# Tile 0's split of cumulated A on VectorE, and GpSimd's per-tile work cut into one operation per step

## The chip, the cores and the metric

The kernel runs on all 8 cores of one Trainium2 chip; each core computes one sequence of the batch of eight. The metric is the device time of the slowest core in microseconds. Before the change the median of 3 runs is 1566.21 us (1560.85 to 1567.87). The engines are named as in the profile: PE is the matrix engine TensorE, PEld its weight load, DVE is VectorE, ACT is ScalarE, POOL is GpSimd and SP is SyncE, which here only issues transfers. An engine works through its own instructions in order; between engines only semaphores order the work.

## The reference, cut to what matters

```python
x = x + 0.5 * ffn(layernorm(x))          # three blocks of two linear layers, quantised weights
x = x + mixer(layernorm(x))              # the stage that is changed
x = x + 0.5 * ffn(layernorm(x))

# mixer: 2048 tokens, width 1024, inner width 2048, 32 heads of 64, state 128
zxbcdt = u @ W_in
dt  = softplus(zxbcdt[..., -32:] + dt_bias);  A = -exp(A_log)
xBC = silu(causal_dwconv(xBC, conv_w, conv_b))       # 4 taps, 18 blocks of 128 channels
y   = ssd(x * dt, A * dt, B, C)          # cumsum of A*dt in a chunk, exp of its differences,
                                         # state carried from chunk to chunk, zero at first
y   = layernorm(y * silu(z)) @ W_out
```

## The kernel before, in words

Everything stays transposed: channels on the partitions, tokens along the free axis, four tiles of 512 tokens. The program is written by hand in one function per engine (`pe_mixer`, `dve_mixer`, `act_mixer`, `pool_mixer`, `sp_mixer`), and the order in these functions is the order in which each engine works. Nothing else schedules it.

Per tile the mixer projects one block for dt ("dt"), 18 blocks through the convolution ("in", `pe_proj`, 8 matmuls each) and 16 blocks for the gate ("z"). A block of the convolution goes round the engines: PE projects it into one of four rotating banks; ACT copies it to `pre` (`act_pre`); POOL copies three columns in front of it from the last tile and saves its own last three in `hal` (`pool_conv`, the "halo copies"); PE convolves it with four diagonal matrices (`pe_conv`, 4 matmuls) as soon as the first halo copy is done; ACT makes tanh and a biased copy of it (`act_conv`); DVE multiplies them to the silu (`dve_silu`); PE transposes it (`pe_xp`); DVE scales the transpose by dt into `xdt` (`dve_xdt`). Each bank is used again four units later, once its reader is done.

The dt path: ACT makes |x| and relu (`act_dt_raw`) and exp and ln of them (`act_dt`); POOL adds them, multiplies by -A into `dta` and splits dt into three bf16 parts in `dsp` (`pool_dt`); DVE cumulates (`dve_scan`, 4 instructions, into `acum`); ACT takes exp of it (`act_expa`, which must read `acum` before it is altered); POOL splits the cumulated A into three bf16 parts in `arhs`, sends them to DRAM for the rows that the decay matmuls need, and spreads the chunk ends into `ende` (`pool_acum`, then `pool_elhs` when that transfer has landed). `pe_tok` transposes these for a tile, and `act_dg` takes the chunk decays from it.

Tile 0 has no predecessor under which to hide, so its work stands alone ("the first tile's stage", t = -1 in the code): dt, two convolution blocks, z 0 to 7, then `pe_tok`, then a loop of 16 steps j = 0 to 15. A step is one projection (block 2+j), one convolution (block 1+j) and one transpose. In between stand layer norms 6 and 7 of the residual stream (tiles 2 and 3; `pe_ln` on PE, `act_ln_sq` and `act_ln_r` on ACT, `dve_ln_mid`, `dve_ln_scale`, `dve_ln_shift` on DVE) and the last residual of the feed-forward (`dve_hook_half`, `dve_cast`). Then the states of tile 0 are made with the other z blocks: `dve_xdec`, `pe_state`, and per block of 512 columns a chain of `act_sbc` (bf16 copy of the state), `pool_sgm` (state times decay) and `dve_sadd` (plus the new part). After that loops of 16 steps follow per tile ("first half": decays, projections of the next tile, and the same POOL work for the tile after it), each with a second half (states, z blocks, output blocks, with `pool_out` storing and loading on POOL's queue).

ACT's functions come from tables: silu, tanh and ln are in different ones, exp is available beside tanh and beside ln.

Of the kernel before, what the change touches and what calls it, by code (L numbers as in the profile page):

```python
# [12 lines left out]
OP = AluOpType  # L13
# [26 lines left out]
def build_program():  # L40
# [690 lines left out]
    def pe_mixer(e):  # L731
# [405 lines left out]

    def dve_tok(e, t):
# [126 lines left out]
    def dve_mixer(e):  # L1265
# [5 lines left out]
        e.memset(ap=expa[:], constant=0.0)  # L1271
        for q in range(4):
# [3 lines left out]
        e.memset(ap=state[:], constant=0.0)  # L1276
        dve_tok(e, 0)
        dve_gmask(e, 0)
        dve_ln_mid(e, 6)
        for j in range(16):  # L1280
# [4 lines left out]
            if 1 <= j < 3:  # L1285
                dve_ln_scale(e, 6, j - 1)
            if 3 <= j < 5:
                dve_ln_shift(e, 6, j - 3)
            if 5 <= j < 7:
                dve_hook_half(e, 0, 3, j - 5)  # L1290
            if j == 7:
                dve_cast(e, 7)
            if j == 9:
                dve_ln_mid(e, 7)
            if 11 <= j < 13:
                dve_ln_scale(e, 7, j - 11)
            if 13 <= j < 15:
                dve_ln_shift(e, 7, j - 13)
            if 9 <= j < 13:
                dve_scan(e, 1, j - 9)  # L1300
        dve_silu(e, 0, 17)
        for t in range(-1, 4):
            n = t + 1
            if t >= 0:
                units = loop1_units(t)
                for j in range(16):
# [10 lines left out]
                    if n < 3 and 9 <= j < 13:  # L1317
                        dve_scan(e, n + 1, j - 9)
# [217 lines left out]
    def act_dg(e, t):  # L1536
        e.wait_ge(s["tokmm"], t + 1)
        if t >= 2:
            e.wait_ge(s["xdec"], 4 * (t - 1))
            e.wait_ge(s["sgm"], 16 * (t - 1))  # L1540
# [53 lines left out]
    def act_mixer(e):  # L1594
# [18 lines left out]
        act_ln_r(e, 6)  # L1613
        for j in range(16):
# [3 lines left out]
            if j == 8:  # L1618
                act_ln_sq(e, 7)
            if j == 10:  # L1620
                act_ln_r(e, 7)
            if j == 14:
# [104 lines left out]
    def pool_dt(e, t, part, U):  # L1727

        e.wait_ge(s["halo"], 2 * U + 2)
        if part == 0:  # L1730
            e.wait_ge(s["dtx"], 2 * t + 2)
            e.wait_ge(s["dtrd"], 2 * t + 2)
            e.tensor_tensor(out=dtr[:], in0=dtr[:], in1=dta[:], op=OP.add).then_inc(s["dtf"], 1)
            e.wait_ge(s["dtf"], t + 1)
# [3 lines left out]
        elif part == 1:  # L1738
# [3 lines left out]
            e.wait_ge(s["sdp"], 5 * t + 1)  # L1742
            e.tensor_tensor(out=dtr[0:96, :], in0=dtr[0:96, :], in1=dsp[0:96, :],
                            op=OP.subtract).then_inc(s["sdp"], 1)
            e.wait_ge(s["sdp"], 5 * t + 2)
        else:
# [3 lines left out]
            e.wait_ge(s["sdp"], 5 * t + 4)  # L1750
            e.tensor_tensor(out=dsp[64:96, :], in0=dtr[64:96, :], in1=dsp[64:96, :],
# [3 lines left out]
    def pool_acum(e, t, part, U):  # L1755
# [3 lines left out]
        if part == 0:  # L1759
            e.wait_ge(s["scan"], 4 * t + 4)  # L1760
            e.wait_ge(s["expa"], t + 1)
# [424 lines left out]
```

## Time and profile before

| | before |
|---|---|
| median of 3 runs | 1566.21 us |
| the profiled execution | 1552.96 us |
| its span on the slowest core (core 3) | 1551.1 us |
| PE busy | 1402.9 us, 90% of the span |
| DVE, ACT, POOL busy | 62%, 52%, 27% |
| mixer, first tile's stage | about 513 to 643 us |
| mixer, rest | about 643 to 1190 us |
| mean granted TensorE clock, both dies | 0.969 and 0.968 of full |

PE is the engine that is nearly always busy, so what counts is where PE waits, and where it runs at the lower of its two clocks after it has waited. The profile gives both: the idle time before an instruction with the releaser in square brackets, and the granted clock of a stretch. A line that names POOL or DVE busy says by itself nothing of the time.

### The profile page before, as it was taken

The numbers are of one execution on the slowest core, as the hardware profiler recorded it, in microseconds if no ns is written. First come the engines' busy times: TensorE is split into PE (matmuls) and PEld (weight loads), VectorE is DVE, ScalarE is ACT, GpSimd is POOL, SyncE is SP. The second block draws the span as 40 slices with busy tenths as digits, with TensorE's granted clock in tenths as the row PEclk, the third lists the DMA queues.
The fourth block names the chain that finished last, engine by engine and source line by source line (L and its number), as shares of the span: only waits on it lengthen the run. The fifth ranks groups of instructions, "written<-read, shape, count | busy, mean of one in ns | idle before, by whom it ended". The sixth has DMA issues, their size and how long they took to land.

```text
span 1551.1 us, 24909 instructions; the slowest of 8 cores (1546.6 to 1551.1 us)
## 1 busy us (share of the span) xinstructions
PE 1402.9 (90%) x7267; PEld 629.6 (41%) x7267; DVE 959.8 (62%) x1230; ACT 812.6 (52%) x1164; POOL 422.9 (27%) x563
## 2 busy tenths in 40 slices
PE   2588899999888786999999999999889899999997
PEld 0233344443444333444444444444334344444443
DVE  4766656666796556568536863786567654534556
ACT  3355445544554556577437743764453664554552
POOL 0011111211222364536724672355343000000000
PEclk9799999999999988899999999999999999999999
DMA  9766486578743635333553454345705201400055
GB/s 266 230 147 170 99 172 134 146 193 212 235 163 104 182 112 137 89 100 105 150 163 100 111 156 158 103 119 163 224 20 183 78 0 55 136 1 1 1 167 186
DMA packets 89896, 204.45 MB, mean 132 GB/s; under 512 B 12404, under 2 KB 21912, under 8 KB 87800
## 3 DMA queue, kind: packets, MB, share of 16 engines
q1 hardware_dynamic: 73976, 148.99, 33.4%
q0 software_dynamic: 14336, 52.21, 13.0%
q10 hardware_dynamic: 1456, 1.67, 0.5%
q8 instruction: 66, 1.08, 0.3%
q14 instruction: 62, 0.51, 0.1%
HBM read 171.99 MB, written 53.87 MB: 146 GB/s over the span
## 4 chain that ended last, share of the span: by engine, by line
PE 74%; DVE 8%; issue 7%; ACT 5%; DMA 3%; POOL 2%; DVEq 0%; SPq 0%; ACTq 0%; POOLq 0%
PE ps L499 36%; PE ps L573 13%; PE ps L725 7%; PE ps L584 3%; PE ps L695 2%; DMA xh<-xin 1%; PE ps L646 1%; ACT ybuf L1397 1%; PE ps L647 1%; PE ps L431 1%; PE ps L411 1%; PE ps L417 1%; PE ps L452 1%; DVE hb L839 1%; DMA wi<-winb 1%
## 5 line engine op out<-in xcount | busy, mean ns | idle before, releaser
L499 PE MATMUL ps<-hb,wbuf 128*128 128x512 bf16 x1536 | 355.6, 390 | 20.5 <-DVE hb L839 10.8
L499 PE MATMUL ps<-ybuf,wbuf 128*128 128x512 bf16 x1536 | 343.7, 381 | 11.6 <-DVE hb L964 3.5
L573 PE MATMUL ps<-hb,wi 128*128 128x512 bf16 x1120 | 266.3, 386 | 11.5 <-DMA wi<-winb 7.2
L499 PEld LDWEIGHTS ps<-hb,wbuf 128*128 128x128 bf16 x1536 | 150.0, 100 | 218.4 <-issue 54.4
L499 PEld LDWEIGHTS ps<-ybuf,wbuf 128*128 128x128 bf16 x1536 | 149.1, 98 | 198.1 <-issue 24.2
L1380 ACT ACTIVATE ybuf<-ps,bc_sb 128x512 bf16<-128x512 f32 x192 | 128.5, 682 | 170.0 <-PE ps L499 169.8
L964 DVE SCALAR_TENSOR_TENSOR hb<-ps,bc_sb,hb 128x512 bf16<-128x512 f32 x192 | 140.1, 748 | 91.9 <-PE ps L499 91.7
L573 PEld LDWEIGHTS ps<-hb,wi 128*128 128x128 bf16 x1120 | 109.1, 99 | 146.5 <-issue 26.1
L1397 ACT ACTIVATE ybuf<-ybuf,lnb_sb,lnw_sb 128x512 bf16<-128x512 bf16 x192 | 138.5, 801 | 0.3
L916 DVE TENSOR_TENSOR sqb<-ybuf 128x2048 bf16<-128x2048 bf16 x48 | 57.8, 1222 | 123.4 <-ACT ybuf L1380 123.4
L1693 POOL DMA_DIRECT2D wdq<-wbuf x48 | 27.2, 567 | 331.2 <-DVE wbuf L883 203.5
L725 PE MATMUL ps<-yb,wo 128*128 128x512 bf16 x512 | 114.9, 379 | 0.0
L1677 POOL DMA_DIRECT2D out<-xh x10 | 7.9, 790 | 367.1 <-DVE xh L972 341.5
L1508 ACT ACTIVATE zs<-ps 128x512 bf16<-128x512 f32 x64 | 37.1, 596 | 101.1 <-PE ps L573 100.9
L1790 POOL TENSOR_TENSOR zs<-yb 128x512 bf16<-128x512 bf16 x64 | 80.3, 1256 | 26.5 <-DVE yb L1221 24.4
L584 PE MATMUL ps<-pre,cd 128*128 128x512 bf16 x288 | 74.7, 386 | 12.1 <-POOL pre L1722 10.2
L1809 POOL TENSOR_TENSOR state<-state,dgt 128x512 f32<-128x512 f32 x64 | 81.5, 1305 | 11.3 <-ACT sbf L1591 10.9
L1171 DVE SCALAR_TENSOR_TENSOR xf<-th,xb 128x512 bf16<-128x512 f32 x64 | 46.9, 734 | 54.8 <-ACT xb L1501 52.5
L1491 ACT CAST pre<-ps 128x512 bf16<-128x512 f32 x72 | 42.1, 585 | 69.9 <-PE ps L573 60.2
L1722 POOL COPY pre<-hal 128x3 bf16<-128x3 bf16 x72 | 26.7, 371 | 180.9 <-ACT pre L1491 180.1
L1397 ACT ACT_TABLE_LOAD x24 | 30.8, 1283 | 85.8 <-DVE ybuf L954 85.8
L1558 ACT ACTIVATE eb<-ps 128x512 bf16<-128x512 f32 x128 | 69.9, 600 | 10.1 <-PE ps L647 9.7
(186 smaller groups left out, 1977.8 us busy)
## 6 DMA issues: line engine op xcount, KB each, us to landing
wi<-winb SPq DMA_DIRECT2D x140, 256.0 KB, 3.2
qi<-wqt SPq DMA_DIRECT2D x32, 512.0 KB, 8.7
xh<-xin SPq DMA_DIRECT2D x16, 1024.0 KB, 11.2
wo<-woutb SPq DMA_DIRECT2D x64, 256.0 KB, 3.7
wdq<-wbuf POOLq DMA_DIRECT2D x48, 256.0 KB, 6.9
wbuf<-wdq SPq DMA_DIRECT2D x48, 256.0 KB, 6.5
out<-xh POOLq DMA_DIRECT2D x10, 1024.0 KB, 6.7
cd<-cdgb SPq DMA_DIRECT2D x72, 128.0 KB, 2.1
```

The source lines that it names most:

```text
L499: mm = e.matmul(out=bank(G % 3), lhsT=wtile(call, w, dc)[:, och * 128:och * 128 + 128], rhs=hchunk(dc, t) if which == 1 else ychunk(n, dc) ...
L573: mm = e.matmul(out=ubank(u), lhsT=wslot(u)[:, dc * 128:(dc + 1) * 128], rhs=hchunk(dc, t), start=dc == 0, stop=dc == 7)
L584: mm = e.matmul(out=ubank(("cv", t, u)), lhsT=dslot(U)[:, i * 128:(i + 1) * 128], rhs=pslot(U)[:, 1 + i:513 + i], start=i == 0, stop=i == 3)
L725: mm = e.matmul(out=ubank(u), lhsT=wohalf(i)[:, j % 8 * 128:(j % 8 + 1) * 128], rhs=yb[:, j * 512:(j + 1) * 512], start=j == 0, stop=j == 15)
L916: e.tensor_tensor(out=sqb[:, h * 2048:(h + 1) * 2048], in0=yhalf(N, h), in1=yhalf(N, h), op=OP.mult).then_inc(s["ysq"], 1)
L964: e.scalar_tensor_tensor(out=hchunk(och, t), in0=bank(G % 3), scalar=bc_sb[:, w * 8 + och:w * 8 + och + 1], in1=hchunk(och, t), op0=OP.add ...
L1171: e.scalar_tensor_tensor(out=conv_dst(t, u), in0=half(th, U), scalar=1.0, in1=half(xb, U), op0=OP.add, op1=OP.mult).then_inc(s["csil"], 1)
L1380: e.activation(out=ychunk(n, och), in_=bank(G % 3), func=AF.Identity, bias=bc_sb[:, w * 8 + och:w * 8 + och + 1], scale=1.0).then_inc(s["y ...
L1397: e.activation(out=ychunk(n, dc), in_=ychunk(n, dc), func=AF.Gelu, bias=lnb_sb[:, c:c + 1], scale=lnw_sb[:, c:c + 1]).then_inc(s["g"], 1)
L1558: e.activation(out=eb[:, (k % 2) * 1024 + hh * 512:(k % 2) * 1024 + hh * 512 + 512], in_=bank(4 + hh), func=AF.Exp).then_inc(s["expe"], 1)
L1790: e.tensor_tensor(out=zslot(t, j), in0=y, in1=y, op=OP.mult).then_inc(s["ysqz"], 1)
L1809: e.tensor_tensor(out=st, in0=st, in1=dgt[:, d0:d0 + 8].unsqueeze(2).to_broadcast([128, 8, 64]), op=OP.mult).then_inc(s["sgm"], 1)
```

## The change

1. The split of tile 0's cumulated A moves from POOL to DVE (`dve_acum0`, six instructions behind the first two silus). POOL keeps the transfer (`pool_asp`). The memset of the state moves ahead of the scans.
2. Tile 0's `act_expa` stands behind z block 3 and not 5. Layer norm 6 moves into the loop of steps: `act_ln_sq` behind `act_dt(1)`, `pe_ln` and `dve_ln_mid` and `act_ln_r` to step 1. Layer norm 7 goes one step later, the feed-forward's last residual too; tile 1's scans move from steps 9 to 12 to steps 3 and 4, and `act_expa(1)` from step 14 to 7.
3. `pool_dt` has six parts and `pool_acum` five where they had three and two. They stand behind the halo copies of one step each: dt in steps 1 to 6, the split in steps 8 to 12 (before: 4 to 6, and 14 and 15). In the later tiles dt stands in steps 7 to 12, the first part of the split in step 15 and the other four behind the second half's state work. The scans of these tiles go one step later.
4. The four multiplications of the zero state by a decay are dropped for tile 0 (`pool_sgm(0, 0)`), and the counts that others wait for with them.

```diff
@@ pe_mixer
-        pe_ln(e, 6)
         for j in range(16):
...
-            if j == 9:
-                pe_ln(e, 7)
+            if j in (1, 10):
+                pe_ln(e, 6 + j // 10)
@@ new on DVE
+    def dve_acum0(e):
+        ar = third(arhs, 0)
+        e.wait_ge(s["scan"], 4)
+        e.tensor_copy(out=ar[0:96, :], in_=acum[0:96, :]).then_inc(s["spa"], 1)
+        e.wait_ge(s["expa"], 1)
+        e.wait_ge(s["spa"], 1)
+        e.tensor_tensor(out=acum[0:96, :], in0=acum[0:96, :], in1=ar[0:96, :],
+                        op=OP.subtract).then_inc(s["spa"], 1)
+        e.wait_ge(s["spa"], 2)
+        e.tensor_copy(out=ar[32:64, :], in_=acum[32:64, :]).then_inc(s["spa"], 1)
+        e.tensor_copy(out=ar[64:96, :], in_=acum[64:96, :]).then_inc(s["spa"], 1)
+        e.wait_ge(s["spa"], 4)
+        e.tensor_tensor(out=ar[64:96, :], in0=acum[64:96, :], in1=ar[64:96, :],
+                        op=OP.subtract).then_inc(s["spa"], 1)
...
@@ dve_sadd
-            e.wait_ge(s["sgm"], k + 1)
+            if k >= 4:
+                e.wait_ge(s["sgm"], k - 3)
+            else:
+                e.wait_ge(s["sbc"], k + 1)
@@ act_mixer
-        for j in range(2, 6):
+        for j in range(2, 4):
             act_zsil(e, 0, j)
         act_expa(e, 0)
-        act_ln_sq(e, 6)
-        for j in range(6, 8):
+        for j in range(4, 8):
             act_zsil(e, 0, j)
...
         act_dt(e, 1)
-        act_ln_r(e, 6)
+        act_ln_sq(e, 6)
@@ pool_mixer
-        pool_acum(e, 0, 0, 1)
-        pool_acum(e, 0, 1, 1)
+        pool_asp(e, 0)
         pool_elhs(e, 0)
         for j in range(16):
             pool_conv(e, 0, 2 + j)
-            if 4 <= j < 7:
-                pool_dt(e, 1, j - 4, 2 + j)
-            if j >= 14:
-                pool_acum(e, 1, j - 14, 2 + j)
+            if 1 <= j < 7:
+                pool_dt(e, 1, j - 1, 2 + j)
+            if 8 <= j < 13:
+                pool_acum(e, 1, j - 8, 2 + j)
...
-                    pool_sgm(e, n, q)
+                    if n or q:
+                        pool_sgm(e, n, q)
                     if t >= 0 and q:
                         pool_out(e, t, q - 1)
+                if 0 <= t and n < 3:
+                    e.wait_ge(s["sgm"], 16 * n + 12)
+                    for part in range(1, 5):
+                        pool_acum(e, n + 1, part, n * 18 + 17)
```

How this moves instructions, at the places where it matters. First ACT between the z blocks and the first steps of tile 0; `zs` is a z block, `expa` the exp of the cumulated A, `lsq` and `v_sb` layer norm 6, `dgt` the chunk decays, `dta` and `dtr` tile 1's dt, `pre` a block on its way to the convolution. Before:

```order
132 L1508 ACTIVATE zs<-ps 128x512 x4
133 L1533 ACTIVATE expa<-acum 32x512
134 L1359 ACTIVATE lsq<-hb 128x2048 x2
135 L1508 ACTIVATE zs<-ps 128x512 x2
136 L1543 ACTIVATE dgt<-ps 128x256
137 L1550 COPY btm<-ps 128x512
138 L1517 ACTIVATE dta<-ps,dtb_sb 128x512
139 L1519 ACTIVATE dtr<-ps,dtb_sb 128x512
140 L1524 ACTIVATE dta<-dta 128x512
141 L1526 ACTIVATE dta<-dta 128x512
142 L1364 ACTIVATE v_sb<-mu_sb 128x512
```

And now:

```order
133 L1552 ACTIVATE expa<-acum 32x512
134 L1527 ACTIVATE zs<-ps 128x512 x4
135 L1562 ACTIVATE dgt<-ps 128x256
136 L1569 COPY btm<-ps 128x512
137 L1536 ACTIVATE dta<-ps,dtb_sb 128x512
138 L1538 ACTIVATE dtr<-ps,dtb_sb 128x512
139 L1543 ACTIVATE dta<-dta 128x512
140 L1545 ACTIVATE dta<-dta 128x512
141 L1378 ACTIVATE lsq<-hb 128x2048 x2
142 L1510 CAST pre<-ps 128x512 x2
143 L1518 ACTIVATE th<-ps,cbh 128x512
144 L1520 ACTIVATE xb<-ps,cbh 128x512
```

The squares of layer norm 6 stood ahead of the last two z blocks and now stand directly ahead of the first `pre` of the loop; the rest of that layer norm follows behind the first tanh.

Next POOL in the steps in which it works on tile 1's dt (`dtr`, `dta`, `dsp`) between the halo copies (`pre<-hal`, `hal<-pre`). Before:

```order
130 L1733 TENSOR_TENSOR dtr<-dtr,dta 128x512
131 L1735 TENSOR_SCALAR dta<-dtr,nega 128x512
132 L1722 COPY pre<-hal 128x3
133 L1724 COPY hal<-pre 128x3
134 L1741 CAST dsp<-dtr 96x512
135 L1743 TENSOR_TENSOR dtr<-dtr,dsp 96x512
136 L1722 COPY pre<-hal 128x3
137 L1724 COPY hal<-pre 128x3
138 L1747 CAST dsp<-dtr 32x512
139 L1749 CAST dsp<-dtr 32x512
140 L1751 TENSOR_TENSOR dsp<-dtr,dsp 32x512
```

And now:

```order
118 L1751 TENSOR_TENSOR dtr<-dtr,dta 128x512
119 L1740 COPY pre<-hal 128x3
120 L1742 COPY hal<-pre 128x3
121 L1754 TENSOR_SCALAR dta<-dtr,nega 128x512
122 L1740 COPY pre<-hal 128x3
123 L1742 COPY hal<-pre 128x3
124 L1760 CAST dsp<-dtr 96x512
125 L1740 COPY pre<-hal 128x3
126 L1742 COPY hal<-pre 128x3
127 L1763 TENSOR_TENSOR dtr<-dtr,dsp 96x512
```

Each pair of halo copies now has at most one full operation, or two small casts, ahead of it.

## Rows read from the trace of the kernel before

**Rows 1.** Busy time by stretch: PE, PEld, DVE, ACT, POOL, granted clock, DMA share, GB/s.

```profile
531.00:545.00 14.00, 8.01 (x50) 3.94 (x49) 1.81 (x3) 10.62 (x11) 5.30 (x7) 0.76 1.02 266
...
738.00:799.00 61.00, 61.00 (x298) 27.84 (x297) 29.71 (x36) 19.55 (x31) 35.46 (x38) 1.00 0.59 177
```

**Rows 2.** Waits, 505 to 645 us: who waited for whom, total us, times, longest.

```profile
PE ps L584 <- POOL pre L1722: 7.4, 3, 3.5
...
PE ps L597 <- POOL ende L1781: 6.0, 1, 6.0
```

**Rows 3.** Timeline of PE, DVE and ACT, 523 to 548 us: start, length, what, idle before.

```profile
523.92 10.52 PE L573 MATMUL ps<-hb,wi 128*128 128x512 bf16 x48 [0.31 <-ACT zs L1508]
...
528.69 1.09 DVE L1171 SCALAR_TENSOR_TENSOR cfm<-th,xb 128x512 bf16<-128x512 f32 x1
...
531.70 1.28 ACT L1533 ACT_TABLE_LOAD   x1
...
533.53 3.69 ACT L1359 ACTIVATE lsq<-hb 128x2048 bf16<-128x2048 bf16 x2
...
545.02 0.69 ACT L1517 ACTIVATE dta<-ps,dtb_sb 128x512 f32<-128x512 f32 x1 [1.70 <-PE ps L573]
...
546.89 0.63 ACT L1526 ACTIVATE dta<-dta 128x512 f32<-128x512 f32 x1
```

**Rows 4.** Chain that ended last: projections of steps 3, 4, 6 and 9.

```profile
555.28 1.73 PE ps L573 x8
...
558.10 1.73 PE ps L573 x8
...
564.09 1.74 PE ps L573 x8
...
579.55 1.73 PE ps L573 x8
```

**Rows 5.** Timeline of DVE and POOL, 560 to 577 us.

```profile
560.77 1.23 DVE L839 TENSOR_TENSOR hb<-hb,nmr_sb 128x2048 bf16<-128x2048 bf16 x1
...
563.41 1.69 DVE L839 TENSOR_TENSOR hb<-hb,nmr_sb 128x2048 bf16<-128x2048 bf16 x1
...
566.73 2.32 POOL L1722 COPY pre<-hal 128x3 bf16<-128x3 bf16 x1 [0.19 <-ACT pre L1491]
...
571.67 0.19 POOL L1722 COPY pre<-hal 128x3 bf16<-128x3 bf16 x1 [0.19 <-POOL dtr L1743]
```

**Rows 6.** Groups of DVE, 505 to 645 us: count, busy us, mean ns, idle before.

```profile
L1171 DVE SCALAR_TENSOR_TENSOR xf<-th,xb 128x512 bf16<-128x512 f32 x16 | 11.7, 729 | 24.1 <-ACT xb L1501 24.1
...
L1181 DVE TENSOR_TENSOR xdt<-ps,dtt 128x512 bf16<-128x512 bf16 x16 | 10.8, 684 | 0.0
...
L972 DVE SCALAR_TENSOR_TENSOR xh<-hb,xh 128x2048 f32<-128x2048 bf16 x4 | 9.0, 2266 | 0.0
...
L813 DVE CAST hb<-xh 128x2048 bf16<-128x2048 f32 x4 | 4.7, 1222 | 0.0
L1134 DVE TENSOR_TENSOR_SCAN acum<-onesf_sb,dta 128x128 f32<-128x128 f32 x8 | 4.4, 580 | 4.3 <-POOL dta L1735 4.3
```

**Rows 7.** Timeline of PE: projections of steps 12 and 14.

```profile
594.07 2.32 PE L573 MATMUL ps<-hb,wi 128*128 128x512 bf16 x8 [2.62 <-DMA wi<-winb]
...
602.03 1.89 PE L573 MATMUL ps<-hb,wi 128*128 128x512 bf16 x8 [0.28 <-DVE xdt L1181]
```

**Rows 8.** Timeline of DVE: the two products of tile 0's states, and a later one.

```profile
616.63 6.18 DVE L1238 TENSOR_TENSOR xdec<-xdt,dgt 128x2048 bf16<-128x2048 bf16 x2 [0.17 <-DVE xdt L1181]
...
625.12 2.38 DVE L1238 TENSOR_TENSOR xdec<-xdt,dgt 128x2048 bf16<-128x2048 bf16 x1
```

**Rows 9.** Waits of PE, 645 to 1180 us.

```profile
PE ps L679 <- DVE yts L1212: 3.5, 2, 2.1
PE ps L584 <- POOL pre L1722: 2.7, 2, 1.6
```

**Rows 10.** Timeline of POOL in the first second half.

```profile
777.64 0.54 POOL L1838 DMA_DIRECT2D out<-xr  x1 [4.15 <-DVE xr L1262]
```

More of the change, by code:

```diff
@@ L1136, in dve_scan @@
                              op0=OP.mult, op1=OP.add).then_inc(s["scan"], 1)
+    def dve_acum0(e):
[12 more added lines that the diff above has]
+                        op=OP.subtract).then_inc(s["spa"], 1)
+        e.wait_ge(s["spa"], 5)
+        e.tensor_copy(out=ende[0:96, :].rearrange("p (q l) -> p q l", q=4),
+                      in_=ar[0:96, :].rearrange("p (q l) -> p q l", q=4)[:, :, 127:128]
+                      .to_broadcast([96, 4, 128])).then_inc(s["spa"], 1)
     def dve_tok(e, t):
@@ L1271, in dve_mixer @@
         e.memset(ap=expa[:], constant=0.0)
+        e.memset(ap=state[:], constant=0.0)
         for q in range(4):
@@ L1284, in dve_mixer @@
                 dve_xdt(e, 0, j - 3)
[L1285 to L1291, printed above, removed]
-                dve_cast(e, 7)
[L1293 to L1300, printed above, removed]
+            if j in (1, 10):
+                dve_ln_mid(e, 6 + j // 10)
+            if j in (2, 3, 12, 13):
+                dve_ln_scale(e, 6 + j // 12, j % 10 - 2)
+            if j in (4, 5, 14, 15):
+                dve_ln_shift(e, 6 + j // 14, j % 10 - 4)
+            if 6 <= j < 8:
+                dve_hook_half(e, 0, 3, j - 6)
+            if j == 8:
+                dve_cast(e, 7)
+            if j in (3, 4):
+                for q in range(2 * j - 6, 2 * j - 4):
+                    dve_scan(e, 1, q)
         dve_silu(e, 0, 17)
@@ L1617, in act_mixer @@
                 act_conv(e, 0, 1 + j)
[L1618 removed]
+            if j == 9:
                 act_ln_sq(e, 7)
[L1620 to L1622 removed]
+            if j in (1, 11):
+                act_ln_r(e, 6 + j // 11)
+            if j == 7:
                 act_expa(e, 1)
@@ L1733, in pool_dt @@
             e.tensor_tensor(out=dtr[:], in0=dtr[:], in1=dta[:], op=OP.add).then_inc(s["dtf"], 1)
+        elif part == 1:
             e.wait_ge(s["dtf"], t + 1)
@@ L1737, in pool_dt @@
             e.wait_ge(s["adt"], t + 1)
-        elif part == 1:
+        elif part == 2:
             if t:
@@ L1742, in pool_dt @@
             e.wait_ge(s["sdp"], 5 * t + 1)
+        elif part == 3:
             e.tensor_tensor(out=dtr[0:96, :], in0=dtr[0:96, :], in1=dsp[0:96, :],
@@ L1745, in pool_dt @@
             e.wait_ge(s["sdp"], 5 * t + 2)
-        else:
+        elif part == 4:
             e.tensor_copy(out=dsp[32:64, :], in_=dtr[32:64, :]).then_inc(s["sdp"], 1)
@@ L1766, in pool_acum @@
             e.wait_ge(s["spa"], 6 * t + 1)
+        elif part == 1:
+            e.wait_ge(s["expa"], t + 1)
             e.tensor_tensor(out=acum[0:96, :], in0=acum[0:96, :], in1=ar[0:96, :],
@@ L1784, in pool_acum, with pool_asp @@
             e.wait_ge(s["spa"], 6 * t + 6)
+    def pool_asp(e, t):
+        e.wait_ge(s["spa"], 6 * t + 5)
+        e.dma_start(out=asp_d[t], in_=third(arhs, t)[0:96, :]).then_inc(s["asp%d" % (t % 2)], 16)
     def pool_ysq(e, t, j):
@@ L1844, in pool_mixer @@
         pool_conv(e, 0, 1)
-        for part in range(3):
+        for part in range(6):
             pool_dt(e, 0, part, 1)
-        pool_acum(e, 0, 0, 1)
-        pool_acum(e, 0, 1, 1)
+        pool_asp(e, 0)
         pool_elhs(e, 0)
```

24 lines of the change are left out of this document (12 added, 12 removed).

## The prediction

> **What bounds the kernel now.** I read the busy shares by stretch first. In the second halves of the mixer PE is busy all the time, 61.00 of 61 us [rows 1]; there only less matmul work would help, and the change removes none. In the first tile's stage it is not: of 531 to 545 us PE works 8.01 of 14 us, at a mean clock of 0.76 [rows 1]. So the change is judged by PE's waits in that stage. The table of waits names the releasers that it touches: the split on POOL (6.0 us, once) and the halo copies on POOL (7.4 us in three waits, the longest 3.5) [rows 2]. The timelines say what stands in front of each. A wait costs PE more than its length: behind the 6.0 us the clock of the stretch is the lower level for some microseconds, which is why its mean is 0.76.
>
> I take three dates on PE and ask what shifts each: the projection of step 4 at 558.10 [rows 4], that of step 14 at 602.03 [rows 7], and the start of DVE's first state product at 616.63 [rows 8].
>
> **Up to step 4: 6.0 us won and given back.** The last z block ends at 523.92 + 10.52 = 534.44 [rows 3]. DVE's six instructions start behind the second silu, at 528.69 + 1.09 = 529.8 [rows 3]. No row shows such a cast or subtraction on DVE. Below, each could take what a quarter of the long cast takes, 1222 / 4 = 0.3 us; above, the 0.73 us of a two-input operation of 512 columns [rows 6]. Six of them are 1.8 to 4.4 us, and I take 3.2 (two near the upper value, four near the lower, and the waits between). They end at 533, before the z blocks do; only at the upper end would PE wait, and then no more than some tenths. So the 6.0 us and the half-clock stretch behind them (about 1.3 us) go.
>
> What is late next is ACT. Behind the last z block (its silu ends at about 535.1) now stand, in one queue: a table load 1.28; the chunk decays and the copy of B, together about 1.0; tile 1's dt, 545.02 to 546.89 + 0.63, so 2.50; and the squares of layer norm 6, 3.69 [rows 3]. Before, the squares ran while PE waited for POOL anyway. The sum is 8.5, so the first `pre` of the loop starts at 543.6, and the convolution of step 1 can start at about 544.5. PE has three projections of 1.73 to do and is through with them at 540.5: it waits 4 us, and runs at the lower level behind that (1.5 us). Its layer norm 6 ends at about 550.5 instead of 548.3. Then comes a chain that PE cannot shorten, since `act_ln_r(6)` stands ahead of the third `pre`, with tanh before and after it: tanh's load, two DVE operations of 0.7, ln's load and two functions (2.6), `pre` 0.6, tanh's load again and two functions (2.6). It ends at about 558.2, and the projection of step 4 needs that bank. So I expect step 4 at 558.1 to 559: nothing is won up to here. Two table loads are added, 2.6 us of ACT by the row of 1.28.
>
> By the Trainium skill (ScalarE: Activation LUTs, What ACT_TABLE_LOAD costs) each switch takes about 2.66 us with the drain. The trace does not agree: from the start of a load at 531.70 to the start of the squares at 533.53 are 1.83 us [rows 3], in which the load of 1.28 and a whole exp fit; no drain is left over. By the page the two loads would cost 5.3 us instead of 2.6, and the time would come out 2.7 us later.
>
> **Steps 4 to 9.** From step 6 to step 9 take 579.55 - 564.09 = 15.46 us where three steps at the rate of 558.10 - 555.28 = 2.82 take 8.46 [rows 4]. The 7.0 us are POOL's: two long operations stood ahead of a halo copy, which then met DVE's residual and took 2.32 us where it takes 0.19 [rows 5]. PE waited 3.4 us and then ran at the lower level. With one operation ahead of each pair of copies that pile is gone: 2.82 us hold one operation of up to 2.1 us.
>
> But now DVE sets these steps. A step has a silu and a product (729 and 684 ns, 1.2 to 1.4 us), and steps 6 and 7 have a residual of 2266 ns, step 8 two casts of 1222 ns: 3.5 to 3.6 us for each of the three steps, 0.7 over the rate, 2.1 us in all. Steps 3 and 4 get two scans each (420 to 580 ns apiece, the mean in the rows is 580) beside half a layer norm: 0.4 us over the rate each [rows 6]. Given back: 2.9 us. Net: -4.1 us.
>
> **Steps 9 to 14.** Before, step 12 waited 2.62 us for its weights, which stand in the transfer queue behind two stores of 1 MB, and from step 12 to 14 went 7.96 us, 2.3 over the rate, for the table loads of layer norm 7 [rows 7]. Total 4.9. The stores, the loads and the layer norm all stay, moved by one step against each other: the weights were just issued 9 us ahead, and I expect 4.2 us. Net: -0.7 us.
>
> **Step 15 and the states.** The longest wait, 3.5 us [rows 2], is the convolution of step 15 behind the split of tile 1. It goes; late next is DVE, which has the last shift of layer norm 7 now in step 15 (0.6 over the rate). Net: -2.9 us. The first state product on DVE takes 6.18 / 2 = 3.09 us beside POOL's four multiplications of the zero state and 2.38 alone [rows 8]: -0.7 us, since PE waits for it. The four multiplications themselves stand on no path of PE beyond this: its z blocks cover the chain of copy, decay and sum behind.
>
> **Collisions.** DVE's second shift took 1.69 us beside POOL's multiplication of dt, the first 1.23: 0.46 us [rows 5]. POOL's thirteen operations now lie in eleven steps in which DVE is the late one; in three of them I charge 0.46: +1.4 us. The Trainium skill (SBUF — State Buffer, Who interferes with whom) says that a DVE instruction with two inputs in SBUF and a GpSimd one that reads SBUF lock each other out for a whole instruction. The trace agrees, 2.32 against 0.19; what it would be at worst is a rival below.
>
> Up to the states: 0 - 4.1 - 0.7 - 2.9 - 0.7 + 1.4 = -7.0 us.
>
> **The later tiles.** PE's waits for halo copies are 2.7 us, in steps 14 and 15 of two first halves. They end with the change. But a wait of up to 2.1 us for DVE's `yts` stands at the end of a first half without any split on POOL [rows 9], so part comes back: between 0 and -2.7 I take -1.5 us. In the second halves POOL gets four parts, about 5.5 us, between the last state work and the store of output block 3. It waited 4.15 us there [rows 10], so that store and the load behind it are some 1.5 us late; the block that needs this load comes two output blocks later, over 7 us. I charge nothing. If that cover were gone, it would be 1.5 us in each of two halves.
>
> Sum: -8.5 us on 1552.96 us of the profiled execution, 1544.5. That execution is 13 us under the median of the runs shown; carried to the median, 1566.21 - 8.5 = 1557.7. I say 1558.
>
> **Rivals.**
> *ACT's queue is no bound (20%).* If PE stays at the full clock at step 1 and the chain behind overlaps better, up to 6 of the 7.3 us won at 534 stay won. For it: ACT is busy only 10.62 of 14 us there; against: the order in its queue, whose sum is from rows. Result -14 us: 1552.
> *The rest of the pipe holds it (22%).* The stores keep their place before step 12's weights, and DVE, 0.7 us over the rate in three steps, may be a full 1.5 us over it. Then steps 4 to 9 give 2 us and step 15 gives 2, the later tiles nothing: -4 us, 1562.
> *Collisions decide (10%).* One mechanism, in steps 1 to 13 of tile 0: each POOL operation meets a DVE one, and each halo copy behind it waits a DVE instruction, so PE waits in every step and falls to the lower clock. It decides from 8.5 / 11 = 0.77 us a step beyond what I charged. For it: 2.32 against 0.19, and 1.69 against 1.23 [rows 5]. Against: a copy has about half a microsecond of slack each step, and only residuals and casts are long. At 1.3 us a step it costs 14.3, 5.8 more than all that is won: 1572.
>
> **How the numbers follow.** The forecast has 48%, its own range is 1554 to 1562. What a measurement of this kernel can tell from no change is about 0.5%, 7.8 us, so the forecast lies on that line: 26 of its 48 are faster, 22 the same. With the first rival (20 faster), the second (1 faster, 20 same, 1 slower) and the third (3 same, 7 slower): faster 47%, same 45%, slower 8%. Range for 8 in 10: 1547 to 1567, down to a little beyond the first rival because the runs themselves lie 7 us apart, up to the unchanged time.
>
> **What would show it.** In the profile after: PE's wait for `ende` is gone, a wait of about 4 us before the convolution of step 1, released by a halo copy or ACT's `pre`, stands in its place; no wait over 1 us for a halo copy from step 2 on; step 4's projection 24.8 to 26 us behind the last early z block; steps 6 to 9 in 10 to 11 us; the state product at 2.4 us each. Wrong would be: step 4 more than 3 us earlier (first rival); halo copies over 1 us in most steps (third); a wait for the load of output block 5.

## The result, and the profile after

The changed kernel takes 1554.67 us (median of 9 runs, against 1560.85 for 9 runs of the kernel before beside it). The ratio is 0.9962, 95% interval 0.9944 to 0.9981: about 5.9 us less. A second comparison, beside the experiments, gave 0.9972 (0.9960 to 0.9984), 4.4 us less. Both intervals lie under 1, but the step is smaller than the 0.5% that the prediction took for the least that one measurement tells from no change. Medians here are of all runs, also of those in which the cores of one die ran at a lower clock, and ratios leave those out. The forecast was 8.5 us less, carried to 1558; that 1554.67 lies even lower is due to its neighbours of that session, which were 5 us under the median that I had started from. What has to be explained is a gain that is 2.6 to 4.1 us too small.

The profiled execution took 1558.36 us, with a span of 1556.5 on core 1. I read core 6, whose mixer starts at 513.09, as that of core 3 does in the rows of before (513.08), so dates can be laid side by side. First the busy time of the two stretches of [rows 1]: PE, PEld, DVE, ACT, POOL, granted clock, DMA share, GB/s.

```profile
531.00:545.00 14.00, 9.86 (x62) 4.42 (x62) 3.55 (x7) 11.87 (x16) 3.65 (x7) 1.00 1.02 300
738.00:799.00 61.00, 60.68 (x295) 28.01 (x300) 29.20 (x40) 23.04 (x37) 33.13 (x43) 1.00 0.54 173
```

In the first stretch PE works 9.86 us instead of 8.01 and the clock is full instead of 0.76; the second half is as before. PE's waits from 505 to 645 us, where [rows 2] had 6.0 for the split and 7.4 for halo copies:

```profile
PE ps L573 <- DVE xdt L1200: 4.9, 7, 1.1
PE ps L711 <- DVE xdec L1257: 4.0, 1, 4.0
PE ps L584 <- POOL pre L1740: 3.6, 3, 1.6
PE ps L573 <- DMA wi<-winb: 2.6, 2, 1.5
PE ps L632 <- DVE xf L1190: 2.3, 2, 1.9
```

No wait is longer than 2 us any more except the one for the state product. They are many and short, and seven of them are for DVE's `xdt` (the numbers of a row are total us, times and longest). PE's timeline at the start of the loop of steps (start, length, what, idle before):

```profile
535.39 1.89 PE L573 MATMUL ps<-hb,wi 128*128 128x512 bf16 x8
538.73 1.89 PE L573 MATMUL ps<-hb,wi 128*128 128x512 bf16 x7 [1.46 <-DMA wi<-winb]
541.73 1.89 PE L573 MATMUL ps<-hb,wi 128*128 128x512 bf16 x8 [1.11 <-DMA wi<-winb]
545.13 1.02 PE L584 MATMUL ps<-pre,cd 128*128 128x512 bf16 x4 [1.51 <-POOL pre L1740]
...
555.58 1.02 PE L584 MATMUL ps<-pre,cd 128*128 128x512 bf16 x4 [1.65 <-POOL pre L1740]
556.44 0.39 PE L632 MATMUL ps<-idb_sb,xf 128*128 128x128 bf16 x4
557.94 3.39 PE L573 MATMUL ps<-hb,wi 128*128 128x512 bf16 x8 [1.11 <-ACT xb L1520]
```

The last row is the projection of step 4, at 557.94. In the timeline of core 3 before it stands at 557.93 (the chain of [rows 4] gives it as 558.10). The 6.0 us at the split are gone, and nothing of them is left at step 4. They went into five waits (core 6), two of which are for weights. The projection itself runs at the lower clock here (3.39 us for what takes 1.89), on six of the eight cores; that comes behind this date, and it costs nothing: from step 4 to step 6 pass 8.09 or 8.10 us on those six and 8.07 on the two cores with the full clock, which then wait 1.2 us for `xdt` instead.

To see where the rest went I took eight dates on PE in each kernel. Each number is the median over the eight cores of one profiled execution, in us behind the mixer's first projection (the first edit is that of the first experiment below, "both edits" the kernel of the section with that name):

| | before | after | after, second | first edit | both edits |
|---|---|---|---|---|---|
| projection of step 4 | 44.8 | 44.9 | 45.0 | 41.0 | 40.9 |
| step 9 | 66.2 | 63.5 | 63.5 | 58.5 | 58.5 |
| step 14 | 89.0 | 86.3 | 86.3 | 81.3 | 81.3 |
| first state matmul | 107.0 | 102.1 | 102.3 | 97.7 | 97.7 |
| first decay matmul | 129.0 | 123.9 | 123.8 | 119.7 | 119.7 |
| statistics of tile 0 | 224.8 | 219.6 | 219.2 | 216.2 | 213.9 |
| statistics of tile 2 | 529.7 | 526.7 | 525.1 | 521.2 | 518.2 |
| feed-forward starts | 675.3 | 672.6 | 671.2 | 667.8 | 664.9 |

At the states the change is 4.7 to 4.9 us ahead, and at the feed-forward 2.7 to 4.1. So something is won in tile 0, less than I had summed, and something is lost in the later tiles.

### The profile page after: what moved, and what is told of

It is laid out like the page before. It is cut to its first block, busy times and chain, and to the rows that moved or that the text cites. A ratio compares the mean times of both kernels' runs of the same rounds, so it can differ in the third digit from the quotient of the medians.

```text
span 1556.5 us, 24922 instructions; the slowest of 8 cores (1539.8 to 1556.5 us)
## 1 busy us (share of the span) xinstructions
PE 1413.6 (91%) x7267; PEld 632.4 (41%) x7267; DVE 963.1 (62%) x1236; ACT 814.5 (52%) x1165; POOL 405.9 (26%) x553
## 4 chain that ended last, share of the span: by engine, by line
PE 74%; DVE 9%; issue 7%; ACT 4%; DMA 4%; DVEq 0%; ACTq 0%; SPq 0%; POOL 0%; POOLq 0%
PE ps L499 37%; PE ps L573 14%; PE ps L725 7%; PE ps L584 3%; PE ps L695 2%; DMA wi<-winb 2%; PE ps L431 1%; PE ps L646 1%; PE ps L647 1%; ACT ybuf L1416 1%; PE ps L411 1%; PE ps L417 1%; DMA ybuf<-lar 1%; DVE hb L838 1%; PE ps L452 1%
## 5 line engine op out<-in xcount | busy, mean ns | idle before, releaser
L499 PE MATMUL ps<-ybuf,wbuf 128*128 128x512 bf16 x1536 | 349.6, 385 | 11.9 <-DVE hb L963 4.2
L1190 DVE SCALAR_TENSOR_TENSOR xf<-th,xb 128x512 bf16<-128x512 f32 x64 | 52.3, 817 | 61.0 <-ACT xb L1520 57.5
L1817 POOL TENSOR_TENSOR zs<-yb 128x512 bf16<-128x512 bf16 x64 | 73.9, 1155 | 29.2 <-DVE yb L1240 26.7
L725 PEld LDWEIGHTS ps<-yb,wo 128*128 128x128 bf16 x512 | 50.1, 98 | 60.4
```

Source lines behind the costliest of these rows:

```text
L499: mm = e.matmul(out=bank(G % 3), lhsT=wtile(call, w, dc)[:, och * 128:och * 128 + 128], rhs=hchunk(dc, t) if which == 1 else ychunk(n, dc) ...
L725: mm = e.matmul(out=ubank(u), lhsT=wohalf(i)[:, j % 8 * 128:(j % 8 + 1) * 128], rhs=yb[:, j * 512:(j + 1) * 512], start=j == 0, stop=j == 15)
L1190: e.scalar_tensor_tensor(out=conv_dst(t, u), in0=half(th, U), scalar=1.0, in1=half(xb, U), op0=OP.add, op1=OP.mult).then_inc(s["csil"], 1)
L1817: e.tensor_tensor(out=zslot(t, j), in0=y, in1=y, op=OP.mult).then_inc(s["ysqz"], 1)
```

## The experiments

Eleven new kernels ran, and the changed kernel a second time. Ratios are to the kernel before on the same chip.

### Layer norm 6 back ahead of the loop

```diff
-        for j in range(4, 8):
-            act_zsil(e, 0, j)
+        for j in range(4, 6):
+            act_zsil(e, 0, j)
+        act_ln_sq(e, 6)
+        for j in range(6, 8):
+            act_zsil(e, 0, j)
...
         act_dt(e, 1)
-        act_ln_sq(e, 6)
+        act_ln_r(e, 6)
```

(And `pe_ln(e, 6)` and `dve_ln_mid(e, 6)` ahead of the loop, the scales in steps 1 and 2, the shifts in 3 and 4.)

> The changed kernel with layer norm 6 back where it was: its squares between z blocks 5 and 6, its sums and its root ahead of the loop, scales in steps 1 and 2, shifts in 3 and 4. Nothing left out. Theory A (moving layer norm 6 behind tile 1's dt is what gave the 6 us at the split back): ACT has 3.7 us less between dt and the first pre, and no ln between tanh in step 1, so the projection of step 4 comes 4 to 5 us earlier than in the changed kernel, and as nothing behind it absorbs a shift the first state product and the end do too: 1550 to 1551 where the changed kernel has 1554.7. Rival B (PE's stretch is bound by its weights, which stand behind two 1 MB stores, and by tile 0's dt chain): the projection of step 0 still waits for its weights, step 4 comes at most 1.5 us earlier, and the time stays within 1.5 us of the changed kernel's.

Step 4 came at 41.0 on every core, where the medians of the changed kernel are 44.9 and 45.0, and the first state matmul at 97.7, 4.5 us earlier: theory A. The edit moves the squares and the root of the layer norm together, so what each of them costs is not known. The feed-forward starts 3.4 to 4.8 us earlier. The ratio is 0.9899, with a wide interval (0.9822 to 0.9976). ACT's timeline (core 5, mixer start 513.55) shows the squares in the gap in which ACT otherwise waited for z blocks, and its root directly behind dt, where exp and ln need no new table:

```profile
532.92 3.71 ACT L1384 ACTIVATE lsq<-hb 128x2048 bf16<-128x2048 bf16 x2
...
543.90 0.63 ACT L1389 ACTIVATE v_sb<-mu_sb 128x512 f32<-128x512 f32 x1
545.70 0.72 ACT L1391 ACTIVATE v_sb<-v_sb,eps_sb 128x512 f32<-128x512 f32 x1 [1.16 <-DVE v_sb L822]
```

### The split alone

The kernel before with part 1 of the change only: `dve_acum0` and `pool_asp`, and

```diff
-        for j in range(2, 6):
+        for j in range(2, 4):
             act_zsil(e, 0, j)
         act_expa(e, 0)
+        for j in range(4, 6):
+            act_zsil(e, 0, j)
         act_ln_sq(e, 6)
```

> The kernel before with the split of tile 0 alone on VectorE (the six instructions, GpSimd keeps the transfer, the exp behind z block 3, the state's memset ahead of the scans). Layer norms, tile 1's dt in 3 parts, its split in steps 14 and 15 and the later tiles are as before. Nothing left out. Theory A (the split was worth 6 to 7.3 us and only the moved layer norm gave it back): step 4 is 4 to 6 us earlier than in the kernel before, the piles of steps 6 to 9 and of step 15 keep their cost (they start earlier by the same amount), and the time is 4 to 6 us under the kernel before: about 0.997. Rival B (the wait only changes its owner): step 4 less than 1.5 us earlier, ratio 0.999 to 1.001.

Step 4 is at 41.0, 3.8 us earlier than before, on every core: just under the 4 to 6 of theory A, and far from rival B. Behind it the piles keep their cost: from step 4 to 9 21.16 us (before 21.42). From 9 to 14 pass 23.89 us on seven cores and 22.65 on one; in the kernel before the same two values occur, 23.9 on two cores and 22.6 to 22.9 on six. They differ in the projection of step 13, which takes 2.8 to 3.6 us instead of 1.89 on the cores with the longer stretch, and these are the ones on which the weights of step 12 came early. So at the first state matmul 2.9 us are left in the median and 4.2 on the one core. The ratio is 0.9959 (0.9918 to 0.9999). The split alone therefore measures the same as the whole change, within the intervals, and the two runs together show what layer norm 6 does: with it ahead of the loop step 4 is at 41.0 in both kernels, with it inside at 45.0.

### Tile 1's dt and split on GpSimd as before

```diff
-            if 1 <= j < 7:
-                pool_dt(e, 1, j - 1, 2 + j)
-            if 8 <= j < 13:
-                pool_acum(e, 1, j - 8, 2 + j)
+            if 4 <= j < 7:
+                for part in range(2 * j - 8, 2 * j - 6):
+                    pool_dt(e, 1, part, 2 + j)
+            if j >= 14:
+                for part in ((0, 1), (2, 3, 4))[j - 14]:
+                    pool_acum(e, 1, part, 2 + j)
```

> The changed kernel with tile 1's dt in three parts at steps 4 to 6, its scans in steps 9 to 12, its exp in step 14 and its split in two parts in steps 14 and 15, as before the change. The split of tile 0, the layer norms and the later tiles are as changed. Nothing left out. By the terms of my sum, this gives back 4.1 us (steps 4 to 9) and 2.9 us (step 15) less 1.4 us of collisions: the first state product 5.6 us later than in the changed kernel, near 107.7 us behind the mixer's first projection. Rival (the cut into single operations gains less, since VectorE and not GpSimd sets steps 4 to 9): 2.5 to 4 us later, 104.5 to 106.

The first state matmul came at 107.95, 5.7 to 5.9 us later: my sum of 5.6, not the rival's 2.5 to 4. That the sum fits so well is in part luck, since its terms do not: steps 4 to 9 give back 4.2 us and what lies behind step 14 1.6, where I had 4.1 and 2.9 less 1.4 of collisions. The ratio is 1.0007 (0.9997 to 1.0017), so without this part nothing is left of the change. (One thing differs from the kernel before: the first of the two casts of 32x512 stands behind the halo copies of step 15 and not ahead of them.) The pile is back, as in [rows 5] (POOL, core 5):

```profile
570.23 2.48 POOL L1768 CAST dsp<-dtr 32x512 bf16<-32x512 f32 x1
572.92 1.35 POOL L1771 TENSOR_TENSOR dsp<-dtr,dsp 32x512 bf16<-32x512 f32 x1 [0.21 <-POOL dsp L1768]
574.46 2.00 POOL L1739 COPY pre<-hal 128x3 bf16<-128x3 bf16 x1 [0.19 <-POOL dsp L1771]
```

A cast on 32 partitions takes 2.48 us, the halo copy 2.00, and PE needs 8.4 us from step 8 to step 9.

### The multiplications of the zero state

```diff
-                    pool_sgm(e, n, q)
+                    if n or q:
+                        pool_sgm(e, n, q)
```

> The kernel before with only the four multiplications of the zero state dropped (and the counts that go with them). Nothing that changes a value is left out. By my sum: the first product on VectorE takes 2.4 instead of 3.1 us each, PE's first state matmul comes 0.7 to 1.4 us earlier, and nothing else: from that matmul to the first decay the same 22.0 us. Rival (the four multiplications were covered by the wait for the transposes): first state matmul within 0.2 us of the kernel before, 107.0 us behind the mixer's first projection.

The median over cores says nothing here (108.4, later than before), since from step 9 to 14 pass 22.65 us on some cores and 23.9 on others, in this kernel as in the one before. On cores with the same step 14 (core 5 before, core 4 here) the first state matmul went from 106.8 to 105.9, 0.9 us, inside my 0.7 to 1.4; the total shows nothing, 0.9996 (0.9983 to 1.0009).

### Where the later tiles lose

Two kernels: one with the whole split of the later tiles behind the state work, one with the later tiles as before, except that one cast of 32x512 moves from step 14, ahead of the halo copies of step 15, to behind them.

```diff
-                    if n < 3 and j == 15:
-                        pool_acum(e, n + 1, 0, n * 18 + 17)
...
-                    for part in range(1, 5):
+                    for part in range(5):
```

> The changed kernel with the first part of the later tiles' split (a bf16 copy of 96x512 in step 15) moved behind the second half's state work, to the other four parts. Nothing left out. Theory A (that copy pushes GpSimd's squares of y and its transfers into VectorE's last silus, so that PE waits 2.3 to 2.5 us in one piece for yts at the end of the first halves and drops to the lower clock): the waits for yts at the end of the first halves of tiles 0 and 1 fall from 2.3 to 2.5 to about 1.5 us, no half-clock stretch follows, and the time is 2 to 3 us less, 1552. Rival B (the silus are late by ACT's order alone): the waits stay over 2 us and the time stays within 1 us.

> The changed kernel with the later tiles as before the change: dt in three parts at steps 7 to 9, scans in 9 to 12, the split in two parts in steps 14 and 15. Tile 0 is as changed. Nothing left out. Theory A (the later tiles' part of the change costs, 1 to 2 us by the dates of the group statistics, since PE's wait for yts grew more than the waits for halo copies shrank): from the first to the second group statistics 2.4 us less than in the changed kernel, time 1553. Rival B (it brings the 1.5 us that I forecast): the same stretch 1.5 us longer, 1556.

Ratios: 0.9926 (0.9881 to 0.9972) and 0.9934 (0.9897 to 0.9971), with the same first stage as the changed kernel (first state matmul 101.9 and 102.1). The feed-forward starts at 668.1 and 669.8, where the changed kernel has 671.2 and 672.6. A single kernel is not enough here, for dates in the later tiles scatter by up to 5 us from core to core. But all fourteen profiled executions have one of three orders of the work in these tiles (the cast aside), so I put the cores together: from the first decay to the statistics of tile 2

| order in the later tiles | executions, cores | mean us |
|---|---|---|
| as before | 4, 32 | 400.4 |
| as changed | 6, 48 | 401.5 |
| as changed, first part of the split moved too | 4, 32 | 398.5 |

The change loses 1.1 us here where I had written 1.5 won, and the copy in step 15 alone is worth 3.0. The second is clear: the means of single executions are 398.1 to 398.7 with the copy moved and 400.4 to 402.9 as changed. The first is not far from the scatter, for as before they are 399.6 to 400.8. Theory A holds for the first kernel: PE's waits for `yts` fall to 1.49 and 1.77 us and the projections behind them keep the full clock. In the second the stretch between the group statistics of tiles 0 and 1 is 1.1 to 2.1 us shorter than in the changed kernel, theory A's direction at less than its 2.4; rival B is excluded. The waits of PE for `yts` from 645 to 1180 us are the same on all eight cores, but for 0.1 us in the longest, before [rows 9], after, and in the kernel with both edits below, which has the copy moved:

```profile
PE ps L679 <- DVE yts L1231: 8.3, 4, 2.5
```

```profile
PE ps L679 <- DVE yts L1232: 6.5, 4, 2.1
```

The halo copies' 2.7 us are gone in both, but 3.5 us for `yts` [rows 9] have become 8.3. The second of the two kernels tells the two apart: with only that one cast behind the halo copies it has no wait for a halo copy either, 6.8 us for `yts`, and the time of before. So the halo copies' wait had only stood in front of one for `yts`, which took its place, and the rest, up to 8.3, comes with the copy in step 15. The end of tile 0's first half in the changed kernel, all engines, core 6:

```profile
721.40 0.61 POOL L1785 CAST arhs<-acum 96x512 bf16<-96x512 f32 x1 [0.20 <-POOL hal L1742]
722.22 1.04 POOL L1817 TENSOR_TENSOR zs<-yb 128x512 bf16<-128x512 bf16 x1 [0.21 <-POOL arhs L1785]
722.34 1.47 DVE L1190 SCALAR_TENSOR_TENSOR xf<-th,xb 128x512 bf16<-128x512 f32 x1 [0.83 <-ACT xb L1520]
...
724.55 0.41 PE L679 MATMUL ps<-eb,xdt 128*64 128x128 bf16 x8 [2.27 <-DVE yts L1231]
...
725.30 3.36 PE L573 MATMUL ps<-hb,wi 128*128 128x512 bf16 x8
```

And with the copy moved (both edits, core 6):

```profile
718.07 1.04 POOL L1826 TENSOR_TENSOR zs<-yb 128x512 bf16<-128x512 bf16 x1
...
719.24 0.69 DVE L1191 SCALAR_TENSOR_TENSOR xf<-th,xb 128x512 bf16<-128x512 f32 x1 [0.83 <-ACT xb L1526]
...
720.68 0.41 PE L679 MATMUL ps<-eb,xdt 128*64 128x128 bf16 x8 [1.49 <-DVE yts L1232]
...
721.26 1.89 PE L573 MATMUL ps<-hb,wi 128*128 128x512 bf16 x8
```

The copy pushes GpSimd's square of `yb` from ahead of VectorE's silu to beside it. The silu takes 1.47 instead of 0.69 us, PE waits 2.27 instead of 1.49, and behind the longer wait the next projection runs at the lower clock, 3.36 instead of 1.89 us (the granted clock of 725.3 to 728.5 is 0.54, of 721.2 to 723.2 with the copy moved 1.00). So 0.8 us of collision cost 2.3 us on this core. Not everywhere: of the 80 such waits of 2.3 to 2.5 us in tiles 0 and 1 over all kernels and cores, 54 have a projection at the lower clock behind them, and of the 96 of 1.3 to 1.9 us one has.

### Stores, weights and GpSimd's queue

The two waits for weights at the start of the loop were not in my forecast. I moved the two stores that stand ahead of these weights.

```diff
-            if u == ("in", 0, 2):
+            if u == ("in", 0, 4):
                 store_half(e, 0, 4)
                 store_half(e, 0, 5)
-            elif u == ("in", 0, 4):
                 sp_x(e, 0, 15)
```

> The changed kernel with the first two 1 MB stores of the mixer issued ahead of the weights of step 2 instead of step 0. Nothing left out. Theory A (ACT's queue holds the projection of step 4, and the wait of 2.3 us for weights at step 0 only stands in front of the wait it replaces): the wait at step 0 goes, the wait before the convolution of step 1 grows to 2 to 4 us, and the projection of step 4 and the first state product (102.2 us behind the mixer's first projection) stay within 0.5 us. Rival B (the stores hold the start of the loop): both come 1.5 to 2.3 us earlier.

The wait at step 0 went and the one before the convolution of step 1 grew to 5.2 us, but both theories missed: step 4 came 2.0 us later (46.9), the first state matmul 2.4 later (104.7), and the ratio was 0.9997 (0.9987 to 1.0007). GpSimd's row on core 5 (mixer start 512.56) tells why, and PE's:

```profile
542.68 2.69 POOL L1824 DMA_DIRECT2D elhs<-asp_d  x4 [8.56 <-DMA asp_d<-arhs]
545.41 0.19 POOL L1740 COPY pre<-hal 128x3 bf16<-128x3 bf16 x1
```

```profile
545.74 1.86 PE L584 MATMUL ps<-pre,cd 128*128 128x512 bf16 x4 [5.18 <-POOL pre L1740]
547.40 3.44 PE L411 MATMUL ps<-hb,onesb_sb 128*128 128x512 bf16 x8
```

ACT had started its `pre` at 543.06, 2.35 us before that copy. GpSimd had waited 8.56 us for the transfer of the split (96 KB, now beside two stores of 1 MB) and then issued four loads, and only then copied. The next kernel keeps the stores there and moves the loads away.

```diff
         pool_asp(e, 0)
-        pool_elhs(e, 0)
         for j in range(16):
             pool_conv(e, 0, 2 + j)
...
+            if j == 7:
+                pool_elhs(e, 0)
```

> The changed kernel with the first two stores ahead of the weights of step 2, as in the run in which the first state product came 2.4 us later, and in addition GpSimd's four loads of tile 0's decay rows (2.7 us of issuing, behind a wait for the transfer of the split) moved from ahead of the halo copy of step 0 to step 7. Nothing left out. Theory A (in that run GpSimd's queue held the loop: it waited 8.6 us for a 96 KB transfer that the stores slowed, then issued for 2.7 us, and only then copied): conv step 1 starts about 1.8 us earlier, at 31.4 us behind the mixer's first projection instead of 33.2, directly behind ACT's pre; step 4 comes 1.8 to 2.6 us earlier, at 44.5 to 45.2. The loads in step 7 then cost up to 1.5 us there. Rival B (the transfers slow ACT or PE in another way): conv step 1 stays at 33 or later and step 4 at 47.

The convolution of step 1 started at 31.44 to 31.54 on all eight cores (33.05 in the median of the run before) and step 4 at 45.1 (46.9): theory A. The ratio is 0.9976 (0.9964 to 0.9988). It also fixes the date of my forecast: freed of weights and of GpSimd's queue, with PE waiting 3.44 us in one piece before step 1, step 4 still comes at 45.1. With layer norm 6 in the loop ACT's queue holds it there.

### Both edits, and two that moved nothing

> The changed kernel with both edits at once: layer norm 6 back ahead of the loop, and the first part of the later tiles' split behind the second half's state work. Nothing left out. Theory A (the two work in stretches that have nothing to do with each other): the first state product at 97.7 us behind the mixer's first projection as with the first edit alone, from there to the first group statistics 115 us as with the second alone, and the last feed-forward at 663.5, 4.4 under either; ratio 0.989. Rival B (both shorten the same thing, since PE in the later tiles is bound by when it starts against its transfers): not below 667, the date of the better single edit.

The first state matmul is at 97.7, the statistics of tile 0 94.2 us behind the first decay, the feed-forward at 664.9: 6.3 us under the second run of the changed kernel, where the single edits bring 3.4 and 3.1. They add up: theory A, though 1.4 us short of its date and with a smaller step in the ratio than it named. The median is 1540.66 us (5 runs, before 1553.85), the ratio 0.9925 (0.9911 to 0.9939). By the ratio that is 11.7 us under the kernel before; only the two kernels below that start from it are as early, and the same within the intervals.

Starting from it, stores 6 and 7 ahead of z block 8's weights:

```diff
-            elif u == ("in", 0, 14):
+            elif u == ("z", 0, 8):
                 store_half(e, 0, 6)
```

> The kernel with layer norm 6 ahead of the loop and the later tiles' whole split behind the state work (first state product at 97.7 us behind the mixer's first projection), with the last two stores issued ahead of the weights of z block 8 instead of step 12. Nothing left out. Theory A (step 12 waits 1.6 to 2.8 us for weights behind these two stores, and nothing else is late there): the wait goes, the first state product comes 1.5 to 2 us earlier, ratio 0.991. Rival B (VectorE is as late, with the transposes' readers 1.1 us behind in step 14 and layer norm 7): under 0.7 us.

The wait for weights went, step 12 came 1.7 us earlier, and step 14 and the state matmul stayed at 81.2 and 97.6, ratio 0.9921 (0.9904 to 0.9939): rival B. PE in steps 13 and 14, core 5:

```profile
587.46 1.89 PE L573 MATMUL ps<-hb,wi 128*128 128x512 bf16 x8 [1.14 <-DVE xdt L1201]
589.82 1.02 PE L584 MATMUL ps<-pre,cd 128*128 128x512 bf16 x4 [0.47 <-POOL pre L1749]
592.18 0.38 PE L632 MATMUL ps<-idb_sb,xf 128*128 128x128 bf16 x4 [1.34 <-ACT xb L1526]
593.64 2.71 PE L573 MATMUL ps<-hb,wi 128*128 128x512 bf16 x8 [1.08 <-DVE xdt L1201]
```

And the scans at one, one and two in steps 3, 4 and 5:

```diff
-            if j in (3, 4):
-                for q in range(2 * j - 6, 2 * j - 4):
+            if j in (3, 4, 5):
+                for q in ((0,), (1,), (2, 3))[j - 3]:
                     dve_scan(e, 1, q)
```

> The same starting kernel, with tile 1's four scans at one in step 3, one in step 4 and two in step 5 instead of two in each of steps 3 and 4. Nothing left out. Theory A (VectorE sets these steps: in 3 and 4 it has silu, product, shift and two scans, in 5 only silu and product): the waits for xdt in steps 5 and 6 (0.4 and 0.8 us) shrink and the first state product comes 0.5 to 0.8 us earlier. Rival B (the residuals of steps 6 and 7 decide): within 0.2 us.

Theory A's gain was there at step 9 (0.5 us, from 17.5 to 17.0 behind step 4) and all but gone at the state matmul, 97.5, which is rival B's; ratio 0.9931 (0.9913 to 0.9948). From step 9 to step 14 pass 22.79 us, to within 0.02 on nearly every core, in the changed kernel, with the first edit, with both, and with the weights early. What paces these steps is not the wait for weights. The table loads and the root of layer norm 7 on ACT, with the late `xb` and `xdt` behind them, stand there in the rows; that they alone set the 22.79 was not tested.

The repeated run of the changed kernel:

> The changed kernel once more, beside the others on one chip. If it moves against the kernel before as it did (ratio 0.996), the differences to the variants are read from ratios; from the mixer's first projection to the last feed-forward's first it should take 672 to 673 us again, where the kernel before takes 675.3.

Ratio 0.9972, the feed-forward at 671.2, nearly a microsecond under the expected 672 to 673.

## Why the prediction was right or wrong

**Up to step 4, 0 won: right.** 44.8 before, 44.9 and 45.0 after. The six instructions take 4.1 us (0.83, 1.37, three of 0.42 and one of 0.68), near my upper end and not the 3.2 I took, and end at 534.0, still ahead of the last z block's end. The reason, ACT's queue with layer norm 6 in it, is shown by the kernels with the norm outside (41.0) and by the one with weights and GpSimd out of the way (45.1). One 4-us wait before the convolution of step 1 was the wrong picture: three waits of 1.46, 1.11 and 1.51 us, two for weights, share it, and the lower clock that I expected behind it did not come there. I had left out that `pool_elhs` stands ahead of the first halo copy (core 6):

```profile
542.06 2.70 POOL L1824 DMA_DIRECT2D elhs<-asp_d  x4 [7.42 <-DMA asp_d<-arhs]
...
543.50 1.05 ACT L1510 CAST pre<-ps 128x512 bf16<-128x512 f32 x2
...
544.80 0.19 POOL L1740 COPY pre<-hal 128x3 bf16<-128x3 bf16 x1
```

On this kernel it costs nothing, since ACT is as late; with the stores two steps later it cost 2 us. The first rival (ACT is no bound) is excluded. The sign that I gave, step 4 at 24.8 to 26 us behind the last early z block, does not follow from my own dates: 558.1 to 559 less 534.44 is 23.7 to 24.6, and 23.5 was measured.

**Steps 4 to 9, -4.1 us: measured -2.8.** Steps 6 to 9 went from 15.44 to 10.49 us, in the range of 10 to 11. The miss is between 4 and 6, 8.1 instead of 6.0 us, where I had given back 0.8. DVE works there without a gap and PE waits for its `xdt`, and two of its silus are long beside GpSimd's parts, 1.2 us in sum over the 0.68 that such a silu takes alone (core 6):

```profile
560.14 1.09 DVE L1190 SCALAR_TENSOR_TENSOR xf<-th,xb 128x512 bf16<-128x512 f32 x1
...
563.71 1.47 DVE L1190 SCALAR_TENSOR_TENSOR xf<-th,xb 128x512 bf16<-128x512 f32 x1
```

These are collisions, which I had charged apart, 1.4 us for all eleven steps. With all of them here the forecast of the stretch would be -2.7; that this is so near is luck, for a third one in step 7 (1.64 us at 570.64) is of the same size.

**Steps 9 to 14, -0.7 us: measured +0.1.** This step failed. I added the wait for weights and the table loads as if each cost time. The wait for weights costs nothing: taken away in the kernel with both edits, it changed no date from step 14 on.

**Step 15 and the states, -3.6 us: measured -2.2**, and -3.2 on core 5. The long wait for the split is gone and the product is at 2.34 us in the mean. On seven of eight cores, though, the projection of step 14 runs at the lower clock, behind three waits of about a microsecond, which gives 1.3 us back (in the second run on four of eight):

```profile
599.32 3.18 PE L573 MATMUL ps<-hb,wi 128*128 128x512 bf16 x8 [1.08 <-DVE xdt L1200]
```

I had counted such drops only behind the waits that I removed, none behind the ones that came.

**Later tiles, -1.5 us: measured +1.1.** The wrong sign, and the larger part of the miss. I bounded it between 0 and -2.7, from waits that end, and left out that the added copy moves the instructions behind it. Without that copy the later tiles gain 1.9 us, near my 1.5. The collision is the one that I had charged in tile 0 and not here. The Trainium skill (SBUF — State Buffer, Who interferes with whom) has it that such pairs of VectorE and GpSimd shut each other out by whole instructions; the trace agrees in kind, 1.47 against 0.69. The second halves show no cost, as said: with five parts there instead of four the kernel was faster.

**Sum.** 0.1 - 2.8 + 0.1 - 2.2 = -4.8 at the states (forecast -7.0), +1.1 behind them (-1.5). That gives -3.7, against measured -4.4 and -5.9 with half widths of 1.9 and 2.9 us. The gain is thus about half to two thirds of the forecast's, and that the time of 1554.67 lies in its range of 1554 to 1562 owes much to the session. The second rival, -4 us, is nearer in the gain, and in its 2 us for step 15 and nothing for the later tiles. Its reason for steps 4 to 9, DVE a full 1.5 us over the rate in three of them, did not come: steps 6 to 9 took 10.5 us, as forecast. The third rival, collisions in every step, did not come: PE's waits put down to halo copies are 3.6 us in all, and two of the three of them, 1.51 and 1.65 us, are those of the first steps, behind `pool_elhs` and ACT's `pre`.

## What to carry to other kernels

Before a moved instruction is priced at nothing, write down what stands behind it in its own queue, and what these will now run beside: 0.8 us of collision became 2.3 us of PE here, since the clock fell behind the longer wait. A wait in a profile is a cost only if what follows was not going to wait anyway; the 6.0 us at the split gave 3.8 us at step 4 where layer norm 6 stayed ahead of the loop, and nothing where it had gone behind tile 1's dt in ACT's queue, and the wait for step 12's weights gave nothing at all. When a change in several parts brings little, undo each: one part here carried the gain and another took 4 us of it.

## What the runs showed that I had not expected

A wait of 1.49 us for `yts` left the clock at full on every core, and one of 2.27 us at the same place did not on 30 of 48. A projection at the lower clock costs nothing where DVE is as late: step 4 to 6 of the changed kernel takes 8.1 us either way. A halo copy of three columns took 2.17 and 2.28 us beside a residual of 2.27 (0.19 at its shortest); PE did not wait for it, ACT's next `pre` did, for 0.7 and 1.3 us. A transfer of 96 KB took 7.4 us from issue to landing while large transfers ran, and 8.6 with the stores beside it, and an engine that waits for it in its queue stands still for all of it. In the kernel of the first experiment the first state matmul comes at 97.6 to 97.7 us on every core, in the changed kernel at 101.3 to 103.8; the later tiles scatter by 2 to 5 us from core to core in every kernel.
